# Overflow blocks in memory of their own, and a third accumulator in use up to the last expert

### What does this kernel compute?

```python
logits = jnp.einsum('th,eh->te', x, gate_w)
scores = jax.nn.softmax(logits, axis=-1)
topk_w, topk_ids = jax.lax.top_k(scores, TOP_K)                 # TOP_K = 6
topk_w = topk_w / (jnp.sum(topk_w, axis=-1, keepdims=True) + EPS)
comb = jnp.zeros((T, N_EXPERTS)).at[jnp.arange(T)[:, None], topk_ids].add(topk_w)
gu = jnp.einsum('th,efh->tef', x, w_gate_up)                    # FFN = 176
g, u = (gu[..., :FFN], gu[..., FFN:])
act = jax.nn.silu(g) * u * comb[:, :, None]
routed = jnp.einsum('tef,ehf->th', act, w_down)
...
x = x + jnp.tanh(g_ffn[1]) * (routed + shared)
```

### Which lines change?

All 64 experts take the three accumulators in turn. The overflow blocks get their own input rows (`ovx`) and results (`ovy`) in a free part of `Z`, take the weight slots 4 and 5 instead of 0 and 1, and are loaded once expert 53 is done. VectorE's two waits ahead of the overflow loop go. The load of accumulator 2 moves behind the overflow loop's loads, straight ahead of that of accumulator 1.

```diff
-    ALT = 54
+    ALT = 64
     home = [x % 3 if x < ALT else x % 2 for x in range(E)]
...
+        ovx = Z[:, 15232:15232 + 2 * ROW].rearrange("p (a d) -> p a d", a=2)
+        ovy = Z[:, 15776:15776 + 2 * D].rearrange("p (a d) -> p a d", a=2)
...
-            sp.wait_ge(added[2], sums_of(2, E))
-            for c in range(4):
-                sp.dma_start(third[c], acc_lines[2][:, 4 * c:4 * c + 4, :]).then_inc(early_in, 16)
-
             sp.wait_ge(ov_ready, 2)
-            sp.wait_ge(tok_ready, E - 2)
-            sp.wait_ge(y_done, E - 2)
+            sp.wait_ge(y_done, E - 10)
...
-                    sp.dma_start(xs_sb[:, j, 0, :], xs_rows[bass.ds(row, P), :]).then_inc(o_x[j], 16)
-                    load_weights(e, j, o_w[j])
+                    sp.dma_start(ovx[:, j, :], xs_rows[bass.ds(row, P), :]).then_inc(o_x[j], 16)
+                    load_weights(e, 4 + j, o_w[j])
+
+            sp.wait_ge(added[2], sums_of(2, E))
+            for c in range(4):
+                sp.dma_start(third[c], acc_lines[2][:, 4 * c:4 * c + 4, :]).then_inc(early_in, 16)
             sp.wait_ge(added[1], sums_of(1, E))
             for c in range(4):
                 sp.dma_start(back[1][:, 4 * c:4 * c + 4, :], acc_lines[1][:, 4 * c:4 * c + 4, :]).then_inc(early_in, 16)
...
-                        in_=y_sb[:, j, 0, :], in_offset=None, compute_op=ALU.add).then_inc(o_add, 16)
+                        in_=ovy[:, j, :], in_offset=None, compute_op=ALU.add).then_inc(o_add, 16)
...
-            dve.wait_ge(added[0], sums_of(0, E - 3))
-            dve.wait_ge(added[1], sums_of(1, E - 2))
             with dve.Fori(0, n) as b:
...
-                    dve.tensor_scalar(y_sb[:, j, 0, :], pY[j][:, 0:D], wtok[:, j, 0:1], None, ALU.mult).then_inc(o_yr, 1)
+                    dve.tensor_scalar(ovy[:, j, :], pY[j][:, 0:D], wtok[:, j, 0:1], None, ALU.mult).then_inc(o_yr, 1)
```

More of the change, by code:

```diff
@@ L1154, in _ @@
                     for k in range(2):
-                        m = pe.transpose(pT[j][:, k * P:(k + 1) * P], xs_sb[:, j, 0, k * P:(k + 1) * P], ident[:, :])
+                        m = pe.transpose(pT[j][:, k * P:(k + 1) * P], ovx[:, j, k * P:(k + 1) * P], ident[:, :])
                     m.then_inc(o_T, 1)
@@ L1161, in _ @@
                         for k in range(2):
-                            pe.matmul(pA[j][:, g * P:(g + 1) * P], wgu_sb[:, j, k, g * P:(g + 1) * P],
+                            pe.matmul(pA[j][:, g * P:(g + 1) * P], wgu_sb[:, 4 + j, k, g * P:(g + 1) * P],
                                       xT[:, j, k, 0:P], start=(k == 0), stop=(k == 1))
                     for k in range(2):
-                        m = pe.matmul(pC[j][0:GU - 2 * P, 0:P], wgu_sb[:, j, k, 2 * P:GU],
+                        m = pe.matmul(pC[j][0:GU - 2 * P, 0:P], wgu_sb[:, 4 + j, k, 2 * P:GU],
                                       xT[:, j, k, 0:P], start=(k == 0), stop=(k == 1))
@@ L1169, in _ @@
                     pe.wait_ge(o_hid, 2 * b + j + 1)
-                    pe.matmul(pY[j][:, 0:D], hid0[:, j, 0:P], wd0_sb[:, j, :], start=True, stop=False)
+                    pe.matmul(pY[j][:, 0:D], hid0[:, j, 0:P], wd0_sb[:, 4 + j, :], start=True, stop=False)
                     r = slice(ODD * j, ODD * j + F1)
-                    pe.matmul(pY[j][:, 0:D], hid1[r, j, 0:P], wd1_sb[r, j, :], start=False, stop=True).then_inc(o_y, 1)
+                    pe.matmul(pY[j][:, 0:D], hid1[r, j, 0:P], wd1_sb[r, 4 + j, :], start=False, stop=True).then_inc(o_y, 1)
         @block.scalar
@@ L1976, in _ @@
                     alone(dve, "dve")
-                    dve.scalar_tensor_tensor(wsel[:, j, 0, :], xs_sb[:, j, 0, CE:CE + K], ovcol[:, j:j + 1],
-                                             xs_sb[:, j, 0, CW:CW + K], ALU.is_equal, ALU.mult, accum_out=wtok[:, j, 0:1])
-                    dve.tensor_copy(toki[:, j, 0:1], xs_sb[:, j, 0, CT:CT + 1]).then_inc(o_tok, 1)
+                    dve.scalar_tensor_tensor(wsel[:, j, 0, :], ovx[:, j, CE:CE + K], ovcol[:, j:j + 1],
+                                             ovx[:, j, CW:CW + K], ALU.is_equal, ALU.mult, accum_out=wtok[:, j, 0:1])
+                    dve.tensor_copy(toki[:, j, 0:1], ovx[:, j, CT:CT + 1]).then_inc(o_tok, 1)
                 for j in range(2):
```

### Where does the old version spend its time?

The page is one execution under the profiler, slowest core; times in us unless marked ns, Lnnn a source line. Parts: engine busy times, 40 slices in busy tenths (PEclk is TensorE's granted clock), DMA queues, the critical chain, the costliest instruction groups (busy, mean ns, idle before and its releaser), DMA issues.

```text
span 756.9 us, 12159 instructions
## 1 busy us (share of the span) xinstructions
PE 622.4 (82%) x3072; PEld 477.0 (63%) x3072; DVE 478.3 (63%) x1604; ACT 284.4 (38%) x641; POOL 433.5 (57%) x482
## 2 busy tenths in 40 slices
PE   3698997466699877799999757999999999999930
PEld 2354553243587755677777536888888888888620
DVE  3887777799587777778888351444444535454425
ACT  2135666777134342344555402232332323232200
POOL 2487888212044431277777661666777777777650
PEclk9999999889799997899999878999999999999975
DMA  6347553575768956467773368999999999998768
GB/s 223 108 168 241 195 177 137 192 280 203 265 242 308 325 181 221 153 212 227 242 244 137 124 213 272 293 241 244 246 249 252 243 257 261 251 261 166 196 114 306
DMA packets 89035, 167.84 MB, mean 222 GB/s; under 512 B 11280, under 2 KB 53712, under 8 KB 88976
## 3 DMA queue, kind: packets, MB, share of 16 engines
q1 hardware_dynamic: 67504, 138.44, 55.1%
q0 software_dynamic: 20608, 27.82, 18.9%
q10 hardware_dynamic: 864, 0.93, 0.3%
HBM read 93.33 MB, written 73.81 MB: 221 GB/s over the span
## 4 chain that ended last, share of the span: by engine, by line
PE 62%; DVE 14%; issue 8%; DMA 7%; POOL 5%; ACT 3%; DVEq 1%; SPq 0%; POOLq 0%; ACTq 0%
PE psum L1098 11%; PE psum L1016 6%; PE psum L1111 6%; PE psum L861 6%; PE psum L1102 5%; PE psum L937 5%; DMA acc<-hh,toki 4%; PE psum L1116 4%; PE psum L1082 3%; PE psum L1027 3%; DVE hh L1647 3%; PE psum L973 2%; PE psum L833 2%; POOL acc L804 2%; PE psum L928 2%
## 5 line engine op out<-in xcount | busy, mean ns | idle before, releaser
L804 POOL DMA_INDIRECT acc<-hh,toki x128 | 187.9, 1468 | 84.5 <-DVE hh L1945 47.8
L1945 DVE TENSOR_SCALAR hh<-psum,wtok 96x256 f32<-96x256 f32 (+3 forms) x128 | 55.9, 477 | 133.7 <-issue 115.0
L764 POOL DMA_INDIRECT xs_rows<-Z,slot x96 | 96.6, 1006 | 43.6 <-issue 26.0
L1098 PE MATMUL psum<-qT,Z 128*128 128x192 f32 (+3 forms) x480 | 100.0, 352 | 0.0
L1098 PEld LDWEIGHTS psum<-qT,Z 128*128 128x128 f32 x480 | 82.3, 193 | 2.9
L682 POOL TENSOR_TENSOR rstd<-mv,neghalf 128x1 f32<-128x1 f32 (+1 forms) x48 | 36.5, 760 | 75.6 <-DVE mv L1435 75.6
L1372 ACT ACTIVATE qT<-psum 128x384 f32<-128x384 f32 (+3 forms) x64 | 33.6, 524 | 96.7 <-PE psum L1082 95.9
L861 PE MATMUL psum<-wt,hTs 128*128 128x512 f32 x128 | 60.8, 619 | 9.4 <-ACT hTs L1196 9.4
L937 PE MATMUL psum<-wt,hh 128*128 128x256 f32 x256 | 57.9, 379 | 0.0
L1111 PE MATMUL psum<-Z,hh 128*96 128x256 f32 (+3 forms) x240 | 56.7, 379 | 0.0
L1102 PE MATMUL psum<-qT,Z 128*112 128x192 f32 (+3 forms) x240 | 53.5, 345 | 0.0
(11 more groups left out here) (347 smaller groups left out, 1257.5 us busy)
## 6 DMA issues: line engine op xcount, KB each, us to landing
Z<-in_wexp SPq DMA_DIRECT2D x62, 496.0 KB, 4.2
xs_rows<-fill SPq DMA_DIRECT2D x64, 272.0 KB, 3.2
kv_rows<-Z SPq DMA_DIRECT2D x12, 688.0 KB, 3.9
kvb<-kv_rows SPq DMA_DIRECT2D x8, 688.0 KB, 6.5
Z<-co_rows SPq DMA_DIRECT2D x8, 688.0 KB
Z<-kv_rows SPq DMA_DIRECT2D x8, 688.0 KB, 6.3
Z<-xs_rows SPq DMA_DIRECT2D x24, 204.0 KB, 4.4
Z<-xs_rows SPq DMA_DIRECT2D x16, 272.0 KB, 4.0
```

Of the source, the lines that this page charges most:

```text
L764: pool.indirect_dma_start(out=xs_rows[:, :], out_offset=bass.IndirectOffsetOnAxis(ap=slot[:, t, k:k + 1], axis=0), in_=H[:, t, :], in_offs ...
L804: pool.indirect_dma_start(out=acc[a][:, :], out_offset=bass.IndirectOffsetOnAxis(ap=toki[0:p, g, j:j + 1], axis=0), in_=y_sb[0:p, s, j, :] ...
L1098: m = pe.matmul(pA[par][:, g * CAP:g * CAP + 2 * p], w[:, s, k, g * P:(g + 1) * P], xT[:, par, k, 0:2 * p], start=(k == 0), stop=(k == 1))
L1945: m = dve.tensor_scalar(y_sb[0:p, s, j, :], pY[par][0:p, j * D:(j + 1) * D], wtok[0:p, g, j:j + 1], None, ALU.mult)
```

### How fast was the old version?

| | us |
|---|---|
| time, median of 3 runs | 758.14 (757.53 to 758.69) |
| the profiled execution's own time | 758.66 |
| its span in the trace | 756.9 |
| PE busy | 622.4 (82%) |
| DVE busy | 478.3 (63%) |
| POOL busy | 433.5 (57%) |
| ACT busy | 284.4 (38%) |
| scatter-adds of the experts (L804, 128 of them), busy | 187.9 |
| POOL idle just before them | 84.5 |

### What was expected?

Bound by a chain on GpSimd and the DMA queues: 726.2 + 6.1 + 0.4 + 6.1 + 0.9 + 3.8 + 0.1 = 743.6 us for accumulator 0's load, against 743.50; end unchanged, so 758.2 us, range 755.0 to 761.5.

### What happened to the run time?

The edit hardly moved the run time (+0.38%).

The changed kernel takes 761.67 us (median; 759.82 to 767.91) against 758.69 us of the kernel before in the same comparison: a ratio of 1.0038, 95% interval 1.0026 to 1.0050. It is 0.38% slower, some 2.9 us. A ratio is taken over all runs of the two kernels, so it can differ a little from the quotient of the medians.

The account below looks back on a forecast made before the run.

Parts of the forecast that it names:

- GpSimd would gain 4.3 us: Experts' adds: 6.1 us in 6 waits for landings go, less a 0.30 us pause each, 4.3 us gained.
- early overflow results: Overflow block: results ready before expert 63's second add at 726.2 us, worth nothing, as its adds wait for accumulator 0.
- expert 63's landing: Ahead of the overflow adds to accumulator 0: this landing enters the path beside 4 MB of loads, 6.1 us.
- 0.4 us: Tail on GpSimd: term between expert 63's 6.1 us add and the first overflow add.
- The two overflow adds: Tail adds to accumulator 0: first 6.1 us beside the loads, second 3.8 us at their tail, 0.9 us pause between.
- early sums: Sums ahead of the end: finished sooner, while the end behind the load of accumulator 0 stays as it is.
- The strongest way to slower: Tail loads: 4 MB last until 743, second overflow add needs 6.1 us or more, about 761 us; slower 0.32.

### Why was the prediction wrong?

758.2 us with no change was forecast, in a range up to 761.5, and the changed kernel took 761.67, 0.38% more than the kernel before. The mechanism was foreseen, a landing of the last expert's add that enters the path; its price was set too low in two terms, the landing and the step from it to the next add.

The main cause: with three accumulators in turn to the end the last expert, 63, adds to accumulator 0, to which the overflow blocks add too, one landing after the other. So its landing and the step behind it came onto the path that sets the end. From the start of its second add to the start of the first overflow add the changed kernel needs 10.40 us; the kernel before needs 2.06. With the accumulators merely rotated, so that expert 63 adds to accumulator 2, the 10.40 us become 1.72 us and the loss is gone (758.41 us against 758.38 for the kernel before). With three accumulators up to expert 53 only, and all the rest of the change kept, the time is 757.39 us. Of the 8.34 us that the changed kernel needs more there, 3.79 remain when the loads of accumulators 2 and 1 are left out, the price of the order alone; the other 4.55 us are what the loads add to the landing.

In the profiled executions the load of accumulator 0 is issued 2.39 us later than before, counted from the experts' first add. Where these went:

| us | before | after | difference |
|---|---|---|---|
| first add to expert 63's second add | 255.39 | 251.08 | -4.31 |
| from that to the first overflow add | 2.06 | 10.40 | +8.34 |
| first overflow add, start to landing | 6.12 | 3.91 | -2.21 |
| pause between the two overflow adds | 0.94 | 0.94 | 0 |
| second overflow add, start to landing | 3.84 | 4.40 | +0.56 |
| landing to the load of accumulator 0 | 0.08 | 0.09 | +0.01 |

Point by point:

- That GpSimd would gain 4.3 us, its 6.1 us of waits less six ordinary pauses, was right: 4.31 us. Its waits for landings went, and six more pauses came, 32.4 us in 103 against 30.6 us in 97.
- That the early overflow results would be worth nothing by themselves was right. They were ready at 723.76 us and their add started at 735.08. With three accumulators up to expert 53 only they were ready 6.5 us before their add, which still started 2.07 us after expert 63's second add, against 2.06 in the kernel before.
- That expert 63's landing would enter the path beside the loads was right. Its term, 6.1 us, was too small: it took 7.95. It had been read off an overflow add issued 1.25 us before the loads began; this add was issued 0.25 us behind the first of them, and they were 4 MB and not 2. Which of the two made it longer was not separated.
- The step that failed most was the "0.4 us" from that landing to the first overflow add. It took 2.45 us. The prediction does not say where its 0.4 came from; the chain before has 0.43 us at that place, from the end of expert 63's issue (POOLq is GpSimd's sequencer, L812 the head of the overflow loop, L819 the line behind the loop's add):

```profile
730.29 0.04 POOLq L812
...
730.47 1.40 POOL acc L804
731.87 0.43 issue
732.30 0.04 POOLq L819
```

  But the sequencer had passed expert 62's landing at 730.26 us (727.02 + 3.24) and was at the head of the loop at 730.29, so that its way to the loop's add ran beside the issue of expert 63's second add (730.46 to 731.88); the first overflow add started at 732.52, 2.26 us after that landing. The cost was there before and mostly hidden. Without any loads in the tail it is 2.45 us too, so it belongs to the order.
- The two overflow adds were put at 6.1 and 3.8 us and took 3.91 and 4.40, 1.6 us less in sum. The loads had moved nearly all of their data when the first one's rows moved (both in the window from 737 to 738 us) and were over when the second one ran. That the second took 4.40 us without loads is mostly its issue, 2.23 us against 1.56 for the first; VectorE's sums ran beside it, but what made it longer was not tested. All terms together miss by 1.85 + 2.05 - 1.6 = 2.3 us, nearly all of the 2.39.
- That the early sums would be done sooner and the end behind accumulator 0's load would stay as it is was right: 13.4 us in both. It does not hold where that load is issued before the other two have ended: with the accumulators rotated their end set VectorE's start, 3.3 us after the issue of accumulator 0's load, and the tail took 16.0 us.
- The strongest way to slower that was named, loads so long that the second overflow add suffers, was not what happened. The loads had landed by 738.38 us, before that add was issued at 739.93: 4 MB in 13.9 us, where the rate before, 2 MB in 8.7 us, would have given 17.4.

Two things stay open. The runs show that large loads hold up an add that starts just behind them, but not by what rule; it is not held to their end, for expert 63's add landed at 732.63 us and the loads took until 738.38. And the profiles do not say what the 2 us ahead of the loop's first add are.

### What carries over to other kernels?

When adds into shared buffers take turns, look at whose turn is last: the buffer that the serial tail adds to next should be one whose last add is already old. Here that alone was worth some 3 us of the changed kernel's time, while the third buffer in the rotation of the last ten experts gave nothing that could be measured. When a wait moves, price not only the wait but also the code behind it that used to run in the shadow of something else. And look at which small transfer a large load is put beside: here the same 4 MB of loads cost 4 to 5 us at whichever add started soon after the first of them (0.25 to 3.9 us), while an add whose rows moved as the loads ended took 3.7 to 3.9 us, hardly more than without loads.

### What did the runs show that was not expected?

- A scatter-add of 80 or 128 rows in the tail landed 3.2 to 3.7 us after its start where no loads ran beside it (4.40 us in one case, whose issue was 0.67 us longer), and in 7.9 to 8.2 us where it started 0.25 to 3.9 us after the first of 4 MB of loads on another queue: 7.95 us for expert 63's add in the changed kernel, 7.93 for the first overflow add when the loads were held back, 8.2 for the second one when the accumulators were rotated. Started 1.25 us ahead of 2 MB of loads, it took 6.12 us. In the changed kernel the adds' queue moved 14 packets in the 4 us in which the loads' moved 350; with the loads left out the same add's 96 packets had all moved 3.2 us after its start. None of the held-up adds waited for the end of the loads: they landed 3.4 to 5.7 us before it.
- From a landing that it stood waiting for to the first add of the following loop GpSimd needed 2.45 us with the loads, with late loads and with none, 2.01 us of it in one stretch for which the profile shows no releaser; the same stretch ahead of the loop's second add took 0.51 us. Where that landing was old, the first add followed the previous one after 0.30 us. What the 2.01 us are is not shown.
